# Products of probabilities and values of two head pairs in one block, one bank and one copy

### What is the reference?

```python
def _attn(x, ctx, Wq, Wk, Wv, Wo, bo):
    q, k, v = (heads of x @ Wq, ctx @ Wk, ctx @ Wv)
    sim = jnp.einsum('bihd,bjhd->bhij', q, k) * scale
    attn = jax.nn.softmax(sim, axis=-1)
    out = jnp.einsum('bhij,bjhd->bihd', attn, v).reshape(b, n, INNER)
    return out @ Wo + bo
# per layer
x = _attn(_ln(x, g1, be1), _ln(x, g1, be1), ...) + x
x = _attn(_ln(x, g2, be2), context, ...) + x
x = geglu(_ln(x, g3, be3)) + x
```

### What does the change do?

In units 0 to 7 the plan has one `pv` step for two pairs, behind the scores of the pair after them, just ahead of `L`. Its eight matmuls (two pairs, two halves of the keys, two heads) write both halves of the columns of the bank, and one ScalarE copy of 128x512 moves them into two neighbouring slots of the ring. A unit of the first layer then has 24 main steps, not 28, so the main steps are 0.333 apart and not 0.286, against side steps whose positions stay. The count of `pv` steps per unit is four in both layers, and indices follow.

```diff
--- before.py
+++ after.py
@@ -107,12 +107,10 @@
                         main.append(("st", u, 2 * p + 2 + jc))
                     elif u + 1 < UNITS:
                         main.append(("st", u + 1, jc))
-                if u < 8:
+                if p % 2:
                     main.append(("pv", u, p))
-                    if p % 2:
+                    if u < 8:
                         main.append(("L", u, p))
-                elif p % 2:
-                    main.append(("pv", u, p))
         if u < 2:
 
             side += [(2.2, ("ln", 0, u + 2)), (3.9, ("xh", 0, u + 2)), (4.6, ("hT", 0, u + 2))]
@@ -346,20 +344,24 @@
 
         def u_index(u, p):
 
-            return 8 * u + p if u < 8 else 64 + 4 * (u - 8) + p // 2
+            return 4 * u + p // 2
 
         def u_end(u):
-            return 8 * (u + 1) if u < 8 else 64 + 4 * (u - 7)
-
-        def unit_of(idx):
-            return idx // 8 if idx < 64 else 8 + (idx - 64) // 4
+            return 4 * (u + 1)
+
+        def u_slot(u, p):
+
+            return 8 * u + p - 1 if u < 8 else 64 + 4 * (u - 8) + p // 2
+
+        def unit_of(slot):
+            return slot // 8 if slot < 64 else 8 + (slot - 64) // 4
 
         def released(eng, n):
 
             if n < 128:
                 eng.wait_ge(p_used, n // 4 + 1)
             else:
-                eng.wait_ge(u_ready, 64 + (n - 128) // 4 + 1)
+                eng.wait_ge(u_ready, n // 4 + 1)
 
         def wait_stacked(eng, u, half):
 
@@ -687,13 +689,13 @@
                     act.activation(Pr[n % NP][:, :], SB[n % NS][:, :], ACT.Exp,
                                    scale=float(DH0 if u < 8 else DH1) ** -0.5).then_inc(exp_done, 1)
                 elif name == "pv":
-                    n = u_index(u, i)
-
-                    act.wait_ge(u_ready, n + 1)
-                    if n >= RING:
-                        w = unit_of(n - RING)
+                    at, n = u_slot(u, i), 2 if u < 8 else 1
+
+                    act.wait_ge(u_ready, u_index(u, i) + 1)
+                    if at + n > RING:
+                        w = unit_of(at + n - 1 - RING)
                         filled(act, ("wo", w, 0) if w < 8 else ("uT", w, 1))
-                    act.activation(U[:, n % RING, :], UB[:, 0:T], ACT.Copy).then_inc(u_free, 1)
+                    act.activation(U[:, at % RING:at % RING + n, :], view3(UB[:, 0:n * T], n), ACT.Copy).then_inc(u_free, 1)
                 elif name == "hT":
                     filled(act, s)
                     if order[s] == 0:
@@ -1029,12 +1031,14 @@
                     if u < 8:
                         emptied(pe, ("v", u, 2 * (i // 4)))
                         emptied(pe, ("v", u, 2 * (i // 4) + 1))
-                        for jc in range(2):
-                            pr = Pr[order[("st", u, 2 * i + jc)] % NP]
-                            for j in range(2):
-                                h = 2 * i + j
-                                ins = pe.matmul(bank[64 * j:64 * j + 64, 0:T], V[:, jc, DH0 * h:DH0 * h + DH0],
-                                                pr[:, j * T:j * T + T], start=(jc == 0), stop=(jc == 1))
+                        for q in range(2):
+                            for jc in range(2):
+                                pr = Pr[order[("st", u, 2 * (i - 1 + q) + jc)] % NP]
+                                for j in range(2):
+                                    h = 2 * (i - 1 + q) + j
+                                    ins = pe.matmul(bank[64 * j:64 * j + 64, q * T:q * T + T],
+                                                    V[:, jc, DH0 * h:DH0 * h + DH0], pr[:, j * T:j * T + T],
+                                                    start=(jc == 0), stop=(jc == 1))
                     else:
                         emptied(pe, ("v", u, 0))
                         pe.wait_ge(zeroed, 1 if u == 8 else 2)
```

### Where does the old version spend its time?

One profiled execution on the slowest core, in us unless ns is written; L12 is line 12 of the kernel. 1 busy time (PEld: TensorE's weight loads), 2 busy tenths in 40 slices (PEclk: granted clock), 3 DMA queues, 4 the chain that ended last, 5 costly groups with the idle time before them and its releaser, 6 DMA issues. The chain is left out here.

```text
span 649.3 us, 12985 instructions
## 1 busy us (share of the span) xinstructions
PE 529.0 (81%) x4176; PEld 410.6 (63%) x4176; DVE 394.5 (61%) x749; ACT 337.0 (52%) x639; POOL 161.4 (25%) x240
## 2 busy tenths in 40 slices
PE   3679998999998899899998957387757965887974
PEld 2557776777686676777776745276545744666754
DVE  6876768758769477487673524265826745646433
ACT  4456665646655466466464341154425644555762
POOL 4301045030220560823104100410506364001011
PEclk9799999999999999999999976597868979878997
DMA  7452261352611525125126161211112312211000
GB/s 243 99 137 60 52 132 34 81 134 67 161 36 45 121 53 122 41 51 121 45 70 188 47 157 43 65 53 48 50 55 61 84 40 76 66 43 35 10 9 8
DMA packets 37425, 49.39 MB, mean 76 GB/s; under 512 B 4335, under 2 KB 34159, under 8 KB 36207
## 3 DMA queue, kind: packets, MB, share of 16 engines
q1 hardware_dynamic: 37362, 48.56, 28.9%
HBM read 26.62 MB, written 4.88 MB: 49 GB/s over the span
## 5 line engine op out<-in xcount | busy, mean ns | idle before, releaser
L687 ACT ACTIVATE p<-bank 128x512 f32<-128x512 f32 x256 | 144.4, 594 | 152.6 <-PE bank L1020 148.0
L770 DVE TENSOR_REDUCE negmax<-bank 128x2 f32<-128x512 f32 x256 | 167.8, 687 | 88.0 <-PE bank L965 85.7
L1020 PE MATMUL bank<-q_hi_lo,k_hi_hi 128*128 128x256 f32 (+1 forms) x384 | 100.3, 312 | 22.5 <-DMA q_hi_lo<-m 15.2
L965 PE MATMUL bank<-k_hi_hi,q_hi_lo 128*128 128x256 f32 (+1 forms) x384 | 89.8, 325 | 21.9 <-issue 6.6
L1020 PE MATMUL bank<-q_hi_max,k_lo_one 128*128 128x256 f32 (+1 forms) x384 | 93.7, 295 | 9.9 <-DMA q_hi_max<-m 9.9
L965 PEld LDWEIGHTS bank<-k_hi_hi,q_hi_lo 128*128 128x128 f32 (+1 forms) x384 | 63.1, 205 | 52.1 <-issue 43.0
L1020 PEld LDWEIGHTS bank<-q_hi_lo,k_hi_hi 128*128 128x128 f32 (+1 forms) x384 | 72.3, 204 | 35.0 <-issue 31.7
L578 POOL TENSOR_TENSOR u<-u,r 128x1024 f32<-128x1024 f32 x16 | 38.0, 2374 | 188.2 <-DMA r<-r_scratch 122.8
L1020 PEld LDWEIGHTS bank<-q_hi_max,k_lo_one 128*128 128x128 f32 (+1 forms) x384 | 70.1, 198 | 11.5 <-issue 10.7
L1036 PE MATMUL bank<-p,v 128*64 128x256 f32 x512 | 69.4, 392 | 0.0
L696 ACT ACTIVATE u<-bank 128x256 f32<-128x256 f32 x96 | 36.9, 385 | 41.1 <-PE bank L1045 32.2
(11 more groups left out here) (156 smaller groups left out, 921.6 us busy)
## 6 DMA issues: line engine op xcount, KB each, us to landing
k_hi_hi<-k_hi_hi SPq DMA_DIRECT2D x64, 128.0 KB, 2.4
q_hi_max<-q_hi_lo SPq DMA_DIRECT2D x64, 128.0 KB, 2.6
r<-r_scratch SPq DMA_DIRECT2D x16, 512.0 KB, 6.1
qk_scratch<-g_t SPq DMA_DIRECT2D x32, 128.0 KB, 2.3
q_hi_lo<-qk_scratch SPq DMA_DIRECT2D x16, 128.0 KB
k_hi_hi<-qk_scratch SPq DMA_DIRECT2D x16, 128.0 KB
q_hi_max<-qk_scratch SPq DMA_DIRECT2D x12, 128.0 KB
k_lo_one<-qk_scratch SPq DMA_DIRECT2D x12, 128.0 KB
```

The costliest lines, as they stand in the source:

```text
L687: act.activation(Pr[n % NP][:, :], SB[n % NS][:, :], ACT.Exp, scale=float(DH0 if u < 8 else DH1) ** -0.5).then_inc(exp_done, 1)
L770: v.tensor_reduce(negm[u % 2][:, ic, p // 4, p % 4:p % 4 + 5:4], view3(bank[:, :], 2), AX.X, ALU.max, negate=True).then_inc(free, 1)
L965: ins = pe.matmul(bank[:, j * T:j * T + T], q_of[0:rk, h, ic * D:ic * D + D], k_of[0:rk, h, :], start=True, stop=True)
L1020: ins = pe.matmul(bank[:, j * T:j * T + T], k_of[0:rk, h, jc * D:jc * D + D], q_of[0:rk, h, :], start=(k == 0), stop=(k == len(terms) - 1))
```

### How long did it take before?

| | |
|---|---|
| time, median of 3 | 648.99 us (645.98 to 652.01) |
| span of the profiled execution | 649.3 us |
| TensorE matmul busy, whole span | 529.0 us (81%) |
| VectorE busy | 394.5 us (61%) |
| ScalarE busy | 337.0 us (52%) |
| in the stretch 210 to 255 us: TensorE, VectorE, ScalarE busy | 42.34, 29.77, 24.83 us |
| granted TensorE clock in that stretch | 1.00 |

### Did it help?

New time over old: 1.0273, so slower.

The changed kernel takes 666.89 us (median of 4 runs, 664.92 to 668.50) against 649.01 us (645.98 to 652.01): a ratio of 1.0273, 95% interval 1.0226 to 1.032. It is 17.9 us slower. The profiled execution took 664.92 us, with a span of 663.0 us. The forecast was 640.5 us, with a range of 634 to 648.

The account below looks back on a forecast made before the run. The prediction took TensorE to set the pace in the first layer's eight units. Of 12.8 us saved (32 x 0.4) it took off about a third for new waits, leaving 8.5 us: 640.5 us, range 634 to 648.

Parts of the forecast that it names:

- what was off the path: First layer, units 0 to 7: ScalarE's copies and the wait for the bank, whose savings were claimed to give nothing.
- fewer copies on ScalarE: First layer: thirty-two copies fewer, pairs of 385 ns each replaced by one of 0.6 us; some 5 us ScalarE does not need.
- the free bank: First layer, products of probabilities and values: a wait for the bank goes, which costs nothing (0.0 us idle before them).
- the saving on TensorE: First layer: 64 blocks of half-width products merged into 32, about 0.4 us for each block that stands alone, 12.8 us.
- entry: TensorE, going into a block of eight half-width products: takes 0.21 us, 0.09 more than ordinary matmuls.
- exit: TensorE, leaving a block of half-width products for ordinary matmuls: about 0.2 us more than another product would cost.
- restart: TensorE, two transposed score products behind a block: 0.34 us where two cost 0.24, 0.10 more.
- the deduction for new waits: First layer, TensorE: a few waits for exponentials, row maxima and their transfers, plus shifted side steps; about a third taken off.
- the full granted clock of 210 to 255 us: First layer, TensorE: busy for 42.3 of 45 us in that stretch, at full granted clock.
- The strongest way to the other side: Four scores in a row wait for a bank behind ScalarE, 0.5 us in 32 groups: 16 us against 12.8 saved, 652 us.

### Why was the prediction wrong?

The prediction had the change 8.5 us faster, 12.8 us saved less 4.3 us of new waits. It is 17.9 us slower.

**Right: what was off the path.** The prediction said that fewer copies on ScalarE and the free bank would give nothing. After the change a copy of 128x512 takes 591 ns where two took 385 ns each, and the products had 0.0 us of idle time before them in both kernels.

**Right in kind, too high in size: the saving on TensorE, 12.8 us forecast.** Merging two blocks of half-width products saves one entry, one exit and a slow start. A merged block took 1.88 us where two took 2.02. Over 28 of the 32 merges the part of TensorE's time that is neither waiting nor lost to the clock fell by 8.2 us, from 274.6 to 266.4, or 0.3 us for each. The prediction took 0.4 us for each, from entry (0.09 us), exit (0.2) and restart (0.10) in single rows; but merging saves 0.14 us in the blocks themselves, exit included, 0.09 at one entry and 0.10 behind one block, 0.33 us together. The Trainium skill, TensorEngine Tiling (Array Packing), section Key Properties, says that a change of tiling mode drains TensorE; the trace agrees, with 0.31 us from the start of the last half-width product to the next full matmul where full matmuls are 0.12 apart.

**Wrong: the deduction for new waits.** The prediction took off "about a third", 4.3 us, for "a few waits for exponentials, for row maxima and for their transfers". What stood in its place was 16.8 us of waits and, without any term in the sum, 10.6 us of lower clock. This is the step that failed. It treated TensorE as the one limit of the first layer because it was 94% busy, and let its time shrink as if all else would move with it. But in each unit a chain runs beside it whose length TensorE's work hardly sets: reciprocal of the sums on VectorE, write to memory, read back of 1 MB in two transfers, and behind that read, in the same queue, 4 KB transfers with the row maxima that the fifth pair's scores need. In one unit, followed in both kernels, those scores started 13.3 us after the reciprocal before the change and 13.5 us after it now. TensorE used to arrive after 12.5 us of other work and waited 0.79 us. The change took the even pair's products and two side steps out of that stretch, so it arrived after 10.4 us and waited 3.03 us. From 75 to 345 us the waits at the fifth pair's scores grew from 6.9 to 14.5 us. Waits for the first half's maxima, which have no such read ahead, went from none to 4.9 us; they take about 2.5 us from issue to use, and TensorE now arrives before that too.

**The main cause of the slowdown is the row maxima queued behind the long read, with too little TensorE work left to cover them.** The number that shows it: with the read cut to half in both kernels, the change costs 2.1 us (641.26 against 639.19) and not 17.9 (666.89 against 649.01), and the waits at the fifth pair's scores are 2.6 us and not 14.5. With the long read issued behind the maxima, those waits fell to 0.9 us, but the kernel took 700.07 us, as the key copies and the output projection then waited (12.4 and 12.1 us). The Trainium skill, DMA: Bandwidth & Descriptors, section Queues, rings and completion order, says that each DMA engine takes the descriptors of a ring in order. The trace agrees: the maxima reach the scores 5.5 us after their issue (133.17 to 138.64) when the read is ahead of them, 3.1 us after it (128.61 to 131.71) when half of the read is, and about 2.5 us after it for the first half's maxima, which have no such read ahead (115.41 to 117.94).

**Missed entirely: the clock.** The prediction took the full granted clock of 210 to 255 us as given for the first layer and had no term for a lower one. After the change TensorE fell to the lower of its two levels in several stretches: 0.92 granted on average from 165 to 210 and from 255 to 300 us. With half the read, all six stretches from 75 to 345 us were at 1.00 again. Most of what the long read makes of the loss comes this way: between the first and the eighth reciprocal, where it adds 12.0 us to the cost of the change, 9.7 us are lower clock and 3.3 us waits, less 1.0 us more saved on TensorE's own work. That the lower clock follows from the waits at the fifth pair's scores is argued, not shown stretch by stretch: it came with three of them (3.5, 2.8 and 3.6 us), but not with a fourth of 3.0 us, and at two more places with other waits (0.8 and 1.0 us; 2.6 us behind VectorE), of the same lengths as in the kernel with half the read, where the clock stayed full.

**Even with half of the long read the forecast gain is not there.** In that pair of kernels the change saves 7.2 us of TensorE's own work and adds 13.5 us of waits, part of them for the first half's maxima and for VectorE's splits. So the deduction of 4.3 us would have been too small there as well.

**The strongest way to the other side was the wrong one.** It had four score products in a row waiting for a bank behind ScalarE, 0.5 us in each of 32 groups. In the changed kernel the score matmuls waited for an exponential once, 0.8 us. The direction it allowed for was right, the mechanism was not.

**Not settled.** The merge with all other steps at their old places took 660.25 us, the wider spacing with separate products 658.9 us, both against 650.68. Each part costs about 1.3%, but the spacing alone did not lengthen the waits at the fifth pair's scores (5.6 us against 6.9); it added waits of the maxima's transposes for VectorE, 4.0 us, and those and the clock (2.1 us more) leave part of its 8.2 us without a named cause. Halving the read also frees the queue for all that comes behind it, not for the maxima alone, and made the kernel before 11.2 us faster by itself. In the changed kernel, though, no wait of TensorE from 75 to 345 us is put down to GpSimd or to the key copies.

### What carries over to other kernels?

An engine that is 94% busy is not alone in setting the time: beside it run chains of nearly fixed length, and its own work is what hides them. Before taking work out of a stretch, measure from the start of such a chain to the step that needs its result, and compare that with the work left. Where the margin is already gone (here a wait of 0.8 us was the sign), what is saved comes back as a wait: 2.1 us less work became 2.2 us more waiting in the unit followed above. Longer waits can cost the clock as well, here 10.6 us beside 16.8 us of added waits. Small urgent transfers behind a large read in one queue wait for that read (5.5 us from issue to use, against 2.5), and moving the read only hands the wait to what comes next (700.07 us); making it smaller helped both kernels (650.35 to 639.19 us, 666.89 to 641.26 us).

### What did the runs show of the hardware?

- Sixteen half-width product records in one block took 1.88 us, 0.14 us less than two blocks of eight. Their starts are no closer together (0.105 us in a block of sixteen, 0.101 us in one of eight): what merging saves is at the two ends, not inside.
- The length of a wait did not by itself tell whether the lower clock came with it. In the changed kernel waits of 3.5, 2.8 and 3.6 us did come with it, one of 3.0 us did not, and one of 2.4 us in the kernel before did not; with the wider spacing alone, one of 1.85 us did (start at 137.9 us, lower clock from 139.2). Here is one such wait's aftermath in the changed kernel, TensorE busy for all of 93.1 to 96.5 us at a granted clock of 0.50 (the column ahead of the DMA share), its first matmul of 256 columns 0.55 us long, where it is 0.35 behind a wait at full clock:

```profile
93.10:96.50 3.40, 3.38 (x16) 3.40 (x16) 0.69 (x1) 1.04 (x2) 3.32 (x2) 0.50 0.04 7
```

- Halving a read of 1 MB in each of eight units made the kernel before 11.2 us faster (650.35 to 639.19), though its waits at the fifth pair's scores had been only 6.9 us from 75 to 345 us.
